# A graph network kernel: 90 instead of 56 adjacency batches counted inside the first attention, with another order of its work, earlier join scatters and a feed-forward product folded into one linear term

**Trace summary.** The page is one execution under the profiler, slowest core; times in us unless marked ns, Lnnn a source line. Parts: engine busy times, 40 slices in busy tenths (PEclk is TensorE's granted clock), DMA queues, the critical chain, the costliest instruction groups (busy, mean ns, idle before and its releaser), DMA issues. The chain is left out here.

```text
span 3086.4 us, 43816 instructions
## 1 busy us (share of the span) xinstructions
PE 1893.5 (61%) x13118; PEld 1556.0 (50%) x13118; DVE 2088.9 (68%) x4792; ACT 1381.1 (45%) x3306; POOL 1675.3 (54%) x1762
## 2 busy tenths in 40 slices
PE   1677777776756676184559774555555555551795
PEld 0466666665655665183434354555555555550343
DVE  2376688888878797478970177777777777776304
ACT  1333344444434443044520056777777777771102
POOL 0476577777766775400002247777777777774121
PEclk6788888877777777596989986777777777775897
DMA  3655466666655665201345323444444444442551
GB/s 89 208 175 160 148 198 210 195 200 209 199 183 176 195 204 177 54 1 54 129 161 218 132 55 104 117 117 120 126 118 117 117 117 117 119 126 59 213 200 55
DMA packets 198183, 437.61 MB, mean 142 GB/s; under 512 B 52730, under 2 KB 98952, under 8 KB 197912
## 3 DMA queue, kind: packets, MB, share of 16 engines
q1 hardware_dynamic: 118274, 260.92, 23.1%
q0 software_dynamic: 68992, 168.64, 21.1%
q10 hardware_dynamic: 10774, 6.13, 0.8%
HBM read 272.91 MB, written 162.63 MB: 141 GB/s over the span
## 5 line engine op out<-in xcount | busy, mean ns | idle before, releaser
L711 POOL DMA_INDIRECT zone<-kv_d,T_ends x830 | 791.6, 954 | 402.8 <-issue 246.9
L749 POOL DMA_INDIRECT zone<-h_d,zone x744 | 706.3, 949 | 226.8 <-issue 222.2
L1386 PE MATMUL ps<-zone 128*128 128x132 f32 x3150 | 507.0, 337 | 442.3 <-ACT zone L979 442.3
L1386 PEld LDWEIGHTS ps<-zone 128*128 128x128 f32 x3150 | 494.9, 248 | 454.4 <-ACT zone L979 450.0
L952 ACT ACTIVATE zone<-zone,minus_node 128x128 f32<-128x128 f32 x1600 | 475.8, 388 | 0.0
L1111 PE MATMUL ps<-R,zone 128*128 x1664 | 340.6, 373 | 120.8 <-ACT zone L844 67.0
L1111 PEld LDWEIGHTS ps<-R,zone 128*128 128x128 f32 x1664 | 307.4, 266 | 142.2 <-issue 133.1
L1363 PE MATMUL ps<-zone 128*128 128x512 bf16 (+1 forms) x1500 | 307.8, 367 | 90.0 <-DVE zone L2022 90.0
L736 POOL DMA_INDIRECT sums_d<-hb,sum_to_i x40 | 38.9, 972 | 507.4 <-ACT hb L937 498.3
L1200 PE MATMUL ps<-zone 128*128 128x136 f32 x1664 | 279.3, 325 | 20.3 <-ACT X L859 5.8
L1200 PEld LDWEIGHTS ps<-zone 128*128 128x128 f32 x1664 | 251.4, 226 | 37.5 <-ACT zone L888 11.2
(11 more groups left out here) (475 smaller groups left out, 2850.4 us busy)
## 6 DMA issues: line engine op xcount, KB each, us to landing
zone<-adj_d SPq DMA_DIRECT2D x18, 3200.0 KB, 10.9
parts_d<-zone SPq DMA_DIRECT2D x104, 544.0 KB, 3.3
state_att<-zone SPq DMA_DIRECT2D x62, 884.0 KB, 3.9
zone<-labels_d SPq DMA_DIRECT2D x52, 512.0 KB, 6.3
adj_d<-zone SPq DMA_DIRECT2D x46, 400.0 KB, 2.4
zone<-kv_d,T_ends POOLq DMA_INDIRECT x830
zone<-h_d,zone POOLq DMA_INDIRECT x744
adj_d<-X SPq DMA_DIRECT2D x14, 400.0 KB, 4.5
```

Source lines behind the costliest of these rows:

```text
L711: nc.gpsimd.indirect_dma_start(out=ring_slots[:, h % RING, at, :], out_offset=None, in_=kv_d, in_offset=bass.IndirectOffsetOnAxis(ap=edge_ ...
L749: nc.gpsimd.indirect_dma_start(out=gathered[b][:, j * w:(j + 1) * w], out_offset=None, in_=table, in_offset=bass.IndirectOffsetOnAxis(ap=i ...
L1386: mm = nc.tensor.matmul(chosen_in[b], chosen_by[b][:, t, :], H_rows[:, t, 0:D + H2], start=(t == 0), stop=(t == NT - 1))
```

**Starting point.**

| | before |
|---|---|
| time, median of 3 runs | 3079.99 us (3079.0 to 3083.4) |
| profiled execution, its own time | 3088.16 us |
| span of the profile | 3086.4 us |
| mean granted TensorE clock | 0.78 of full speed |
| PE (TensorE matmul) busy | 1893.5 us, 61% |
| DVE (VectorE) busy | 2088.9 us, 68% |
| ACT (ScalarE) busy | 1381.1 us, 45% |
| POOL (GpSimd) busy | 1675.3 us, 54% |

**Reference program.**

```python
# layer 0: attention over edges, 8 heads, then a feed-forward layer
q, k, v = (feat @ Wq), (feat @ Wk), (feat @ Wv)          # (n, 8, 16) each
scores = einsum('ehd,ehd->eh', k[src], q[dst]) / sqrt(128)
a = segment_softmax(scores, dst)
rst = layernorm(segment_sum(v[src] * a, dst) + feat, ln1_g, ln1_b)
h = rst @ W1 + b1                                        # 512 hidden
h = where(h >= 0, h, prelu_w * h)                        # prelu_w per hidden unit
out0 = layernorm(rst + (h @ W2 + b2), ln2_g, ln2_b)
# layer 1: normalized neighbour sums of x over the edges (degrees from src)
# layer 2: typed linear maps and an attention over edges, 4 heads
# layer 3: a linear map, normalized neighbour sums, relu, a linear map
```

**Change tried.**

- The lists of batches per group become 2 in groups 13 to 26 and 3 after them (0 where they were 0), 91 in all; the code makes an odd sum even, so 90 batches run in the first attention and 58 are left for the late stage.
- The order in a group changes: TensorE puts counting units between the spreads of the queries, and a third batch's units between those of the second half; ScalarE makes its 0/1 matrices later in the group but further ahead; VectorE makes the first one-hots of a group of three at the end of the group before; TensorE no longer waits for all evictions of a group's counts, except in the groups that use the same bank for the node counts.
- The seven join scatters stand after 20 of the 25 gathers of last rows instead of after all.
- In the feed-forward layer, `prelu_w * W2` times the negative part is written as a linear term: with `W2_below = prelu_w * W2`, the product `W1 @ W2_below` is made once, `b1 @ W2_below` is added to `b2`, and `W2` becomes `W2 - W2_below`. Each tile then needs four products for the positive part and one with the folded matrix, instead of four and four, and VectorE no longer makes the negative part.

```diff
-    SIDE = [0 if g < PLANES_AT + PLANES + 1 or g in (LABELS_AT + 5, JOINS_AT + 3) or g >= GROUPS - 2 else 1 if g < NT + 2 else 2 for g in range(GROUPS)]
+    SIDE = [0 if g < PLANES_AT + PLANES + 1 or g in (LABELS_AT + 5, JOINS_AT + 3) or g >= GROUPS - 2 else 2 if g < NT + 2 else 3 for g in range(GROUPS)]
...
+        def units_in(g):
+
+            units = range(2 * SIDE_BEFORE[g], 2 * SIDE_BEFORE[g + 1])
+            return units[:4], units[4:]
+
...
-        above, under = (hT, hT2), tuple(x[:, :, :].rearrange("p c n -> p (c n)") for x in (hb, hn))
...
+        above = (hT, hT2)
+        W1_turned, W_linear = hn, hb[:, 0, :]
...
                 nc.gpsimd.indirect_dma_start(out=finals0[:, t * F0:(t + 1) * F0], out_offset=None, in_=parts_d,
                                              in_offset=bass.IndirectOffsetOnAxis(ap=last_part_i[:, t:t + 1], axis=0)).then_inc(JS[f"final_landed{int(t in halves[1])}"], 16)
-            pool.wait_ge(neutral_written, 16 * 6)
-            pool.wait_ge(JV.sem, JV["rows"])
-            for c in range(SB):
-                nc.gpsimd.indirect_dma_start(out=joins_d, out_offset=bass.IndirectOffsetOnAxis(ap=join_to_i[:, c:c + 1], axis=0),
-                                             in_=join_rows[:, c, :], in_offset=None).then_inc(JS["scattered"], 16)
+                if t == NT - 6:
+                    pool.wait_ge(neutral_written, 16 * 6)
+                    pool.wait_ge(JV.sem, JV["rows"])
+                    for c in range(SB):
+                        nc.gpsimd.indirect_dma_start(out=joins_d, out_offset=bass.IndirectOffsetOnAxis(ap=join_to_i[:, c:c + 1], axis=0),
+                                                     in_=join_rows[:, c, :], in_offset=None).then_inc(JS["scattered"], 16)
...
+            spread_labels(2)
             for g in range(GROUPS):
-                if g + 1 < GROUPS:
-                    spread_labels(2 * g + 2)
+                early_units, late_units = units_in(g)
...
-                for i in range(2 * SIDE_BEFORE[g], 2 * SIDE_BEFORE[g + 1]):
+                for i in early_units:
...
                         nc.scalar.copy(view(parts_out[h % 2][:, s0:s0 + n, :], "p s w -> p (s w)"), ps[4 + u % 2][:, 0:n * F0]).then_inc(FS["evicted"], 1)
+                    if i == 0:
+                        for late in late_units:
+                            counts_kept(late)
+                        if g + 2 < GROUPS:
+                            spread_labels(2 * g + 4)
...
                 nc.scalar.copy(lift[:, cols], ps[2 * k + 1][:, 0:THALF]).then_inc(JA.sem, 1)
+            act.wait_ge(JT.sem, JT["W1 turned"])
+            nc.scalar.copy(view(W1_turned[:, :, :], "p c i -> p (c i)"), ps[3][:, :]).then_inc(JA.sem, 1)
+            act.wait_ge(JT.sem, JT["folded"])
+            nc.scalar.copy(W_linear, ps[3][:, 0:D]).then_inc(JA.sem, 1)
...
-            def expanded(g, q, tiles_at):
+            def expanded(g, q, tiles_at, steps=range(4)):
...
-                for j in range(4):
+                for j in steps:
                     at = (q % 2) * 4 + j
                     mm = nc.tensor.matmul(ps[q % 2][:, j * 128:(j + 1) * 128], spread[h % 2][:, at * 128:(at + 1) * 128],
                                           Q[:, bass.ds(tiles_at[4 * q + j], 128)], start=True, stop=True)
-                mm.then_inc(FS["expanded"], 1)
+                if j == 3:
+                    mm.then_inc(FS["expanded"], 1)
...
                 nc.tensor.transpose(ps[2][:, 128:256], raised, ident[:, :]).then_inc(FS["back"], 1)
-                if more:
-                    expanded(g + 1, 1, tiles_at)
...
-                for i in range(2 * SIDE_BEFORE[g], 2 * SIDE_BEFORE[g + 1]):
+                for i in early_units[:1]:
+                    counts(i)
+                if more:
+                    expanded(g + 1, 1, tiles_at, (0, 1))
+                for i in early_units[1:2]:
+                    counts(i)
+                if more:
+                    expanded(g + 1, 1, tiles_at, (2, 3))
+                for i in early_units[2:]:
                     counts(i)
                 if 0 <= g - PLANES_AT < PLANES:
                     steps_of(g - PLANES_AT)
-                bank_read(g)
                 if 2 <= g < NT + 2:
+                    bank_read(g)
                     past_tiles(g - 2)
                 pe.wait_ge(FS["hot"], g + 1)
                 group_sums(g, 0)
                 if more:
                     expanded(g + 1, 2, tiles_at)
+                for i in late_units[:1]:
+                    counts(i)
+                if more:
                     expanded(g + 1, 3, tiles_at)
+                for i in late_units[1:]:
+                    counts(i)
                 group_sums(g, 1)
...
+            pe.wait_ge(PV.sem, PV["W2 parted"])
+            for c in range(FC):
+                mm = nc.tensor.transpose(ps[3][:, c * 128:(c + 1) * 128], W1[:, c * 128:(c + 1) * 128], ident[:, :])
+            mm.then_inc(JT.sem, 1)
+            pe.wait_ge(JA.sem, JA["W1"])
+            for c in range(FC):
+                nc.tensor.matmul(ps[3][:, 0:D], W1_turned[:, c, :], W2_below[:, c, :], start=(c == 0), stop=(c == FC - 1))
+            for c in range(FC):
+                mm = nc.tensor.matmul(ps[3][:, D:2 * D], hb[:, c, :], W2_below[:, c, :], start=(c == 0), stop=(c == FC - 1))
+            mm.then_inc(JT.sem, 1)
+            pe.wait_ge(JA.sem, JA["folded"])
+            pe.wait_ge(JV.sem, JV["b2"])
 
             def ffn_first(t, b):
-                wait(pe, S["hidden"], 2 * (t - 1))
+                wait(pe, S["read"], 2 * (t - 1))
                 for c in range(FC):
+                    if c == FC // 2:
+                        wait(pe, S["result"], t - 1)
+                        nc.tensor.matmul(product_in[b][1][:, 0:D], xT[b][:, :], W_linear, start=True, stop=False)
                     mm = nc.tensor.matmul(product_in[b][2 * (c // 2)][:, (c % 2) * 128:(c % 2 + 1) * 128], W1[:, c * 128:(c + 1) * 128], xT[b][:, :], start=True, stop=True)
                 mm.then_inc(S["first"], 1)
...
             def ffn_second(t, b):
                 pe.wait_ge(S["read"], 2 * (t + 1))
-                wait(pe, S["result"], t - 1)
                 for c in range(FC):
-                    nc.tensor.matmul(product_in[b][1][:, 0:D], above[b][:, c * 128:(c + 1) * 128], W2[:, c, :], start=(c == 0), stop=False)
-                pe.wait_ge(S["hidden"], 2 * (t + 1))
-                for c in range(FC):
-                    mm = nc.tensor.matmul(product_in[b][1][:, 0:D], under[b][:, c * 128:(c + 1) * 128], W2_below[:, c, :], start=False, stop=(c == FC - 1))
+                    mm = nc.tensor.matmul(product_in[b][1][:, 0:D], above[b][:, c * 128:(c + 1) * 128], W2[:, c, :], start=False, stop=(c == FC - 1))
                 mm.then_inc(S["second"], 1)
...
+                done_ahead = int(SIDE[g] > 2)
                 if SIDE[g]:
-                    onehots(SIDE_BEFORE[g])
+                    onehots(SIDE_BEFORE[g] + done_ahead)
                 products(g, 1)
                 maxima(g)
                 if SIDE[g] > 1:
-                    onehots(SIDE_BEFORE[g] + 1)
+                    onehots(SIDE_BEFORE[g] + done_ahead + 1)
                 hots(g)
                 weigh(g)
+                if g + 1 < GROUPS and SIDE[g + 1] > 2:
+                    onehots(SIDE_BEFORE[g + 1])
...
                         last = v.tensor_scalar(W2_below[:, c, :], W2[:, c, :], pw[:, c:c + 1], None, ALU.mult)
+                        v.tensor_scalar(hb[:, c, :], ones[:, :], b1[:, c:c + 1], None, ALU.mult)
                     done(last)
+                    told(v.tensor_tensor(W2[:, :, :], W2[:, :, :], W2_below[:, :, :], ALU.subtract), PV.sem, PV["W2 parted"])
...
+            dve.wait_ge(JT.sem, JT["folded"])
+            dve.wait_ge(JA.sem, JA["folded"])
+            told(v.tensor_tensor(rows_in["L0_gnn_b2"][:, :], rows_in["L0_gnn_b2"][:, :], ps[3][:, D:2 * D], ALU.add), JV.sem, JV["b2"])
...
-                wait(dve, S["second"], t - 1)
-                for side in range(2):
-                    dve.wait_ge(S["read"], 2 * t + side + 1)
-                    for k in range(2):
-                        c = 2 * side + k
-                        last = v.tensor_scalar(under[b][:, c * 128:(c + 1) * 128], product_in[b][2 * side][:, k * 128:(k + 1) * 128], b1[:, c:c + 1], 0.0, ALU.add, ALU.min)
-                    last.then_inc(S["hidden"], 1)
                 if t:
                     ffn_result(t - 1, 1 - b)
```

More of the change, by code:

```diff
@@ L488, in gnn_kernel @@
         PV = Marks(sem("prep_made"), ("ident", 1), ("steps past", 1), ("cont", 1), ("al sums", 1), ("planes_read", 2), ("labels", 1), ("cont read", 1),
[L489 to L492, removed]
+                   ("end rows", 1), ("ends", 1), ("starts read", 1), ("end labels read", 4), ("join lines", 1), ("join to", 1), ("W2 parted", 1))
+        JT = Marks(sem("join_turned"), ("ends", 1), ("spread", 2), ("end rows", 1), ("turned", 1), ("W1 turned", 1), ("folded", 1))
```

(2 more changed lines are left out.)

**Effect.** The kernel now needs 1.5% more time.

| | before | changed |
|---|---|---|
| median of 4 runs | 3079.59 us (3079.0 to 3083.4) | 3123.27 us (3120.67 to 3134.17) |
| ratio, 95% interval | | 1.0147 (1.0125 to 1.0169): slower |
| profiled span | 3086.4 us | 3123.2 us |

A forecast was written before the change was run, and what follows sets the result against it. The kernel was taken as one chain of stages on one core, each bounded by its own engine (VectorE, GpSimd's gathers, TensorE). The terms -54 + 45 - 15 - 6 = -30 gave 3050 us, range 3015 to 3082 us.

The forecast's parts named there:

- The late stage: Late counting of adjacency batches, bounded by VectorE: 34 of 92 batches leave it at 1.6 us each, 54 us gained.
- A second batch a group: First attention, 14 groups: VectorE takes over the pace from GpSimd's gathers, some 20 us a group, 0.8 us lost each.
- A third batch a group: First attention, 20 groups: VectorE's work makes 20.8 us a group, with waits near 22, 1.7 us lost each.
- The way to a slower time: First attention's fuller groups lose VectorE's overlap; each of 34 batches costs 3.26 us or more, giving 3116 us; chance 0.09.
- The feed-forward stage: Feed-forward stage, bounded by TensorE: one product replaces four a tile, 75 fewer, 20 us, counted as 15 us gained.
- The joins: Joins: six GpSimd gathers placed behind the join scatters bring these forward by 7.6 us, counted as 6 us gained.

**Why the prediction was wrong.**

**The main cause.** The forecast was 3050 us. The changed kernel took 3123.3 us against 3079.6 before, because groups of the first attention with three adjacency batches wait for buffers. The one-hots of a batch (the result of VectorE's two comparisons) have two buffers; with three batches in a group VectorE had to wait twice a group until TensorE had counted an earlier batch, which it did only behind the softmax and between the spreads of the next group's queries. VectorE stood idle 92.5 us ahead of these comparisons in the groups 27 to 49, where it had idled 0.2 us with two batches a group. With the batches held to two a group, and all else of the change kept, the kernel took 2994.6 us. With all 90 batches, but the first and third of a group counted earlier, it took 3052.2 us and this idle time was 36.2 us; with the counts also stored earlier, so that the two staging buffers behind them came free in time, 3015.7 us and 6.5 us. So a change of order alone, which added no buffer, took 108 us off the changed kernel. TensorE's mean granted clock in these groups rose with it from 0.75 to 0.83, and how much of the 108 us that gave was not told apart; a third buffer was not tried.

Point by point:

- **The late stage** was forecast to lose 54 us, and lost 55.1: 34 batches at 1.62 us. Right.
- **A second batch a group** was forecast to cost 0.8 us in each of 14 groups, 11 us (its own 20 us less 19.4 are 0.6). With the new order it cost nothing: 276.6 us for these groups with two batches, 276.0 with one. VectorE was busy 39.3 of 40 us there, and GpSimd still issued 32 gathers, against 33 with one batch.
- **A third batch a group** is the step that failed. VectorE's work in a group of three was forecast at 20.8 us "and with waits near 22", so 20 x 1.7 = 34 us. The work was right: VectorE was busy 62.6 us in three such groups, 20.9 each. The waits for one-hot buffers alone were not 1.2 but 6.2 us, and the group 27.2 us; the groups 27 to 49 took 138.9 us more than before. The forecast added the busy time of an engine and put a small round number for the waits; the code said that a batch's one-hots wait for the last but one batch to be counted, and where in TensorE's order that count stood.
- **The way to a slower time** that was named, a lost overlap in which each of 34 moved batches costs its 3.26 us of VectorE, came near the measured time with 3116 us, but by luck: 14 of them cost nothing, and 20 cost 167.1 / 20 = 8.4 us each in the groups 27 to 49, measured against the kernel with at most two batches.
- **The new order** had no term of its own in the forecast, and was a gain as well: 26.0 us in the groups 0 to 12, which carry no batch at all. Before, ScalarE made two 0/1 matrices of the next group ahead of the exponential. The timeline of such a group before (L842 and L844 make a matrix, L1719 ends the maxima, L869 is the exponential, L1111 spreads queries of the next group, L1221 brings the exponential back):

```profile
269.28 1.15 ACT L842 ACTIVATE zone<-zone,minus_id 128x1024 f32<-128x1024 bf16 x1
...
270.17 0.28 DVE L1719 TENSOR_TENSOR zone<-ps,zone 128x128 f32<-128x128 f32 x1
...
270.46 1.15 ACT L844 ACTIVATE zone<-zone,ones 128x1024 f32<-128x1024 f32 x1
...
271.52 0.29 ACT L869 ACTIVATE zone<-zone 128x128 f32<-128x128 f32 x1
...
271.83 2.07 PE L1111 MATMUL ps<-R,zone 128*128 x8 [2.76 <-ACT zone L844]
...
273.70 0.42 PE L1221 MATMUL ps<-ident,zone 128*128 128x128 f32 x1
```

  and after (L1761, L877, L1128 and L1239):

```profile
262.06 1.50 PE L1128 MATMUL ps<-R,zone 128*128 x8
...
263.24 0.28 DVE L1761 TENSOR_TENSOR zone<-ps,zone 128x128 f32<-128x128 f32 x1
...
263.55 0.31 ACT L877 ACTIVATE zone<-zone 128x128 f32<-128x128 f32 x1 [1.11 <-DVE zone L1761]
...
263.92 0.33 PE L1239 MATMUL ps<-ident,zone 128*128 128x128 f32 x1 [0.36 <-ACT zone L877]
```

  From the end of the maxima to the transposition it was 273.70 - 270.45 = 3.25 us before, and 263.92 - 263.52 = 0.40 after. The matrices held it up twice: the exponential began 1.1 us late, and TensorE, which spreads queries ahead of the transposition, had waited 2.76 us for the second matrix. The changed kernel with the batches of before (56, one or two a group) took 3015.5 us, and with ScalarE's matrices put back in their old place as well 3044.6 us, 29.1 more; its groups 0 to 12 then took 290.2 instead of 262.9 us. The groups 27 to 49 with the batches of before gained 28 us as well (462.3 against 490.1) and kept that with the matrices put back (462.0), so by elimination it is from TensorE's order; there its granted clock rose too, from 0.75 to 0.83, and what each gives was not told apart.
- **The feed-forward stage** was forecast at 15 us and gave 12.2. TensorE is busy 33.7 instead of 36.9 of 40 us and no longer the bound throughout: the folded product opens the sum in the bank of the result, so it waits until VectorE has read an earlier result there, 6.3 us in all, in three places.
- **The joins** were forecast at 6 us, from six gathers that come to stand behind the scatters, and gave 7.8. The gathers are five, since the scatters stand behind 20 of 25; at 1.25 us they are 6.3. The rest lies ahead of them: from group 50 to the first gather of the joins it took 27.5 us instead of 30.0. So the forecast was near by a wrong count.

So 54 + 15 + 6 us of forecast gain were right within 3 us each, 54 us of gain in the attention (26 and 28) were not seen, and one loss of 167 us, forecast at 34, outweighed all.

A gap that comes back on the engine that should be full is what the Trainium skill ("Perfetto Trace Analysis", section "Optimization Strategy") calls consistent bubbles, and it names too few buffers as what that can mean. This case's trace agrees in part: the gap ahead of VectorE's comparisons was 6.2 us a group in three groups of three batches, and in all such groups it went from 92.5 to 6.5 us when the same two buffers came free earlier; more buffers were not tried.

Even with these waits almost gone a third batch does not pay here: 57.5 us in the attention for 20 batches, 2.9 us each, against 1.62 us each in the late stage. The comparison takes longer in the attention, where it reads PSUM as f32 (2287 ns for 2048 elements) while the late stage reads bf16 from SBUF, by the changed kernel's rows of 1560 to 1620 us:

```profile
L1658 DVE TENSOR_TENSOR zone<-zone 128x2048 bf16<-128x2048 bf16 x37 | 45.2, 1220 | 0.0
L1659 DVE TENSOR_TENSOR zone<-zone 128x800 bf16<-128x800 bf16 x38 | 21.7, 570 | 0.0
```

The Trainium skill ("VectorE: DVE Perf Modes", section "The perf-mode tier table") gives 2293 ns for a two-tensor operation of 2048 f32 elements in SBUF and 1224 ns for bf16 in SBUF, and puts one with any operand in PSUM at the slower rate of the two. The traces agree with 2287 and 1220 ns. Which of the two, the type or the place, costs it here was not tried.

**What to carry to other kernels.**

Work moved beside a paced loop was free here while the engine that took it had room and its buffers turned over in time (the second batch: 276.6 against 276.0 us for 14 groups). So count the uses of a buffer in one turn of the loop against the number of buffers, and find where in the reader's order the release stands, before adding a third use to two buffers. Busy time alone gave 20.8 us a turn, and with the waits for buffers it took 27.2. Where the third use is wanted, release it earlier first (here: count ahead of the softmax, store ahead of the sums), and look at the next pair of buffers behind it. And a change of order deserves a term of its own: two operations taken out from ahead of an answer that other engines wait for were worth 26 us here.
